# A mixture-of-experts kernel: TensorE's loop over 56 tiles written out

### Which function is being tuned?

```python
x = x + _L0_conv_ref(_ln_c(x), L0_conv_W_weight)   # 32 x 128 x 14 x 14: 5 taps over 8 frames, softmax weights
t = _to_tokens(x)                                  # 6272 tokens of 128 channels
t = t + _L0_ffn_ref(_ln_t(t), L0_ffn_Wr, L0_ffn_W1, L0_ffn_W2)
...
# _L0_ffn_ref: 8 experts, the best 2 for each token
logits = xf @ Wr
probs = softmax(logits); w, idx = top_k(probs, 2)
h = gelu(xf @ w1)              # 128 -> 512
acc + g[:, None] * (h @ w2)    # 512 -> 128
```

### What does the change do?

TensorE's hardware loop becomes a loop of the program that builds the kernel. The 56 tiles stand one behind the other in TensorE's instructions, and counts to wait for are constants. The 16 table values are still read ahead of each 14 tiles. All other engines keep their loops.

```diff
             pe.wait_ge(s_tab, 5)
-            with pe.Fori(0, ITERS) as it:
+            for it in range(ITERS):
                 w = experts(it * UN, UN + AHEAD - 1)
                 for r in range(UN):
                     i = it * UN + r
```

### What did one profiled run look like?

The page is one execution under the profiler, slowest core; times in us unless marked ns, Lnnn a source line. Parts: engine busy times, 40 slices in busy tenths (PEclk is TensorE's granted clock), DMA queues, the critical chain, the costliest instruction groups (busy, mean ns, idle before and its releaser), DMA issues.

```text
span 401.5 us, 9330 instructions
## 1 busy us (share of the span) xinstructions
PE 297.1 (74%) x2960; PEld 274.7 (68%) x2961; DVE 303.7 (76%) x496; ACT 217.6 (54%) x530; POOL 233.7 (58%) x234
## 2 busy tenths in 40 slices
PE   2859995697775563059993969999999889993361
PEld 2739995596765563048993859998999779993240
DVE  0199799899999984989885439898898939893491
ACT  1984175483652735436773537776777647773000
POOL 8000000787788787787777777777777636665000
PEclk9965598577659556559998789999999989998565
DMA  8960000111111136215112333333333312100999
GB/s 260 361 170 2 0 2 0 46 42 47 47 35 46 46 87 154 74 38 155 57 55 63 102 98 103 104 99 100 105 104 98 95 46 73 46 32 7 350 382 223
DMA packets 39110, 39.73 MB, mean 99 GB/s; under 512 B 6112, under 2 KB 32098, under 8 KB 39088
## 3 DMA queue, kind: packets, MB, share of 16 engines
q1 hardware_dynamic: 28624, 21.77, 19.3%
q0 software_dynamic: 7232, 13.10, 9.8%
q10 hardware_dynamic: 3232, 4.59, 3.6%
HBM read 22.08 MB, written 18.27 MB: 100 GB/s over the span
## 4 chain that ended last, share of the span: by engine, by line
PE 42%; DVE 29%; issue 11%; ACT 6%; DMA 5%; POOL 4%; POOLq 0%; SPq 0%; ACTq 0%; DVEq 0%
DVE pr L720 6%; PE ps L521 6%; PE ps L599 5%; PE ps L601 5%; PE ps L600 5%; PE ps L613 5%; PE ps L612 5%; PE ps L614 5%; POOL expert_rows L340 4%; PE ps L588 3%; ACT junk L380 3%; DVE xh L759 2%; DMA big<-expert_rows 2%; DVE x_all L935 2%; DMA convw<-in_L_ffn_Wr 1%
## 5 line engine op out<-in xcount | busy, mean ns | idle before, releaser
L314 POOL DMA_INDIRECT slot_rows<-rows,idx x98 | 116.1, 1184 | 89.2 <-DVE idx L810 59.6
L340 POOL DMA_INDIRECT expert_rows<-pr,xa x112 | 108.9, 972 | 45.2 <-issue 36.8
L911 DVE TENSOR_SCALAR pr<-ps,hscale 128x1024 f16<-128x1024 f32 x57 | 73.2, 1284 | 37.9 <-PE ps L614 35.8
L463 ACT ACTIVATE ps<-ps,zscale 128x1024 f32<-128x1024 f32 x58 | 63.1, 1088 | 31.4 <-PE ps L601 31.0
L612 PE MATMUL ps<-w2hi,pr 128*128 x448 | 79.6, 222 | 0.0
L613 PE MATMUL ps<-w2lo,pr 128*128 x448 | 79.5, 221 | 0.0
L614 PE MATMUL ps<-w2hi,pr 128*128 x448 | 79.5, 221 | 0.0
L913 DVE SCALAR_TENSOR_TENSOR pr<-ps,hscale,pr 128x1024 f16<-128x1024 f32 x57 | 73.2, 1284 | 2.0
L599 PE MATMUL ps<-pr,w1hi 128*128 128x256 f16 x232 | 65.8, 283 | 1.3 <-DVE pr L913 1.0
L521 PE MATMUL ps<-ident,pr 98*128 98x98 f32 x336 | 60.0, 360 | 9.0 <-DVE pr L741 9.0
L601 PE MATMUL ps<-pr,w1lo 128*128 128x256 f16 x232 | 65.7, 283 | 0.0
(11 more groups left out here) (141 smaller groups left out, 423.7 us busy)
## 6 DMA issues: line engine op xcount, KB each, us to landing
xa<-slot_rows SPq DMA_DIRECT2D x59, 130.0 KB, 2.2
big<-expert_rows SPq DMA_DIRECT2D x9, 448.0 KB, 7.4
x_all<-in_x SPq DMA_DIRECT2D x3, 784.0 KB, 13.9
big<-in_L_ffn_W ACTq DMA_DIRECT2D x1, 2048.0 KB, 12.7
out<-x_all SPq DMA_DIRECT2D x4, 490.0 KB, 8.5
expert_rows<-pr,xa POOLq DMA_INDIRECT x112, 2.2
slot_rows<-rows,idx POOLq DMA_INDIRECT x98, 2.6
out<-x_all SPq DMA_DIRECT2D x3, 392.0 KB, 9.6
```

The lines of the kernel that those rows point to most:

```text
L314: nc.gpsimd.indirect_dma_start(slot_dram, bass.IndirectOffsetOnAxis(idx[b][:, j, q:q + 1], 0), rows[b][:, j, q, :], None).then_inc(s_sc[b] ...
L340: nc.gpsimd.indirect_dma_start(y_dram, bass.IndirectOffsetOnAxis(xg[r][:, u, C:C + 1].bitcast(U32), 0), ysb[r][:, u, :], None, bounds_chec ...
L463: nc.scalar.activation(ps_h[k], ps_h[k], ACT.Gelu, scale=zscale[:, 0:1]).then_inc(s_gelu, 1)
L911: TS(hi, ps_h[k], hscale[:, 0:1], None, ALU.mult).then_inc(s_hh, 1)
```

### What were the times without the change?

| | us |
|---|---|
| time, median of 3 runs (401.34 to 403.04) | 401.44 |
| profiled execution: its time | 403.35 |
| profiled execution: its span | 401.5 |
| busy: TensorE, VectorE, GpSimd, ScalarE | 297.1, 303.7, 233.7, 217.6 |
| TensorE's part of the expert stage | 174.4 to 365 |
| one wait of TensorE there for the load of a tile | 7.0 |
| from one `turn` to the next behind each of the three stops that no releaser explains | 4.48, 3.19, 4.5 |
| from one `turn` to the next elsewhere | 2.87 to 2.88 |

### What was expected?

TensorE was taken to set the expert stage's pace, with GpSimd's ceiling near. Idle time of 2.97 and 2.73 us plus about 1.3 us of slow clock after each made 8.3 us saved: 393 us, range 390.5 to 398.

### Faster or slower?

The edit saved 0.62% of the run time.

With TensorE's loop written out the kernel takes 400.56 us (median of 20 runs, 398.75 to 402.12); the kernel before takes 403.06 us beside it (20 runs, 401.34 to 405.22; its first three had given 401.44). The ratio is 0.9938, 95% interval 0.9921 to 0.9955: faster by 2.5 us, 0.6%, and not by the 8 forecast. The profiled execution took 399.77 us, its span is 397.9.

The account below looks back on a forecast made before the run.

Parts of the forecast that it names:

- TensorE sets the pace: Expert stage: TensorE's tiles follow each other at 2.88 us without any wait between them.
- three stops of 8.6 us together: TensorE's stream stops only where a loop body of 14 tiles ends: 3.95, 0.98 and 3.71 us.
- the short stop of 0.98 us: Second loop-body end on TensorE: price of reading 16 table values ahead of 14 tiles, which the change leaves.
- the rest of the long ones: First and third loop-body ends: the jump back, whose code has to be brought in; 2.97 and 2.73 us go.
- The jump's term of the sum: Idle time of TensorE that goes with the jump back at the two long stops: 2.97 and 2.73 us.
- slow clock behind the long stops: Tiles after the first and third stops run at a fallen clock; about 1.3 us after each would go.
- the early part: Before the stops: gains nothing, since tile 15 waits for the first scatter and its load.
- GpSimd's backlog: GpSimd's scatters, 2.56 us a tile from 215.22: 56th tile not before 356.0, so at most 10.7 us gained.
- The way to the slower side: Expert stage: four times the straight code brought in starves TensorE, three stops of 4 us more, 406 us; slower, chance 0.07.

### Why was the prediction wrong?

- **That TensorE sets the pace, with three stops of 8.6 us together: right.** Its tiles follow at 2.87 us before and after, and what shortened the stops shortened the kernel, down to 391.6 us, where GpSimd's pace took over.
- **That the short stop of 0.98 us is the price of the table reads and the rest of the long ones is the jump: this step failed.** The long stops were read as a jump to code that has to be brought in, 2.97 and 2.73 us. The queue that brings in instructions has no packet between 223.3 and 365.0 us in the kernel before, and the three jumps lie in between. The main cause of the small gain is that the long stops are the reads themselves, which the change leaves in place. Of the four reads of 16 values two take 1.1 to 1.2 us and two 3.9 to 4.1, in the kernel before and in the one after alike. With the loop written out the stops were still 3.08, 0.29 and 3.24 us. With the same instructions and only the starts of two blocks moved by 8 bytes, to multiples of 16 (so that each read 18 values and not 16), the long stops fell to 0.76 and 0.79 us and the kernel to 393.2 us. With the quick block moved 8 bytes off, its stop rose from 0.29 to 3.83 us and the kernel to 407.2.
- **The jump's term of the sum was far too large: nearly 3 us at each long stop, where it is 0.5 to 0.9.** The stops shrank by 0.87, 0.69 and 0.47 us; the short one, which was to stay as it was, shrank as well. Where every tile reads its one offset by itself, and no block is read, the kernel took 394.2 us with the loop and 391.6 without: 2.6 us, of which 1.04, 0.69 and 0.75 us can be placed behind the three jumps, against the 2.5 us that the change gave. So the direction of the forecast came out by a small price that the jump does have, and not by the one that was argued.
- **That slow clock behind the long stops would go with them, 1.3 us each: it did not, since they stayed.** After the change the tiles behind them still took 4.56 and 4.44 us by the starts of their turns, the first at a granted clock of 0.76. With the long stops cut to 0.8 us by the blocks' starts, these tiles took 3.01 and 2.91 us, 1.5 us less each: the term was a fair size, hung on the wrong cause.
- **That the early part gains nothing, since a tile there waits for its load: right, nearly.** TensorE came to this wait 0.9 us earlier, stood 7.6 us and not 7.0, and went on 0.4 us earlier.
- **That GpSimd's backlog is a ceiling at 356.0 us for its last tile: right, but not reached.** After the change that scatter started at 364.3. In the kernel with neither blocks nor loop it started at 355.84, with GpSimd never idle for longer than its 0.30 us between pieces. That kernel gained 11.5 us, a little more than the 10.7 that were called the most.
- **The way to the slower side, starving on longer code: it did not happen.** The instruction queue moved 27 packets instead of 11, and no stop came from it. Three stops of 4 us more would by the forecast's own terms have given 405 us (401.4 + 12 - 8.3), not 406.

The trace of before held the answer. The reading of the short stop as reads and of the long ones as reads and a jump took for granted that three reads of 16 values cost the same. The profile's row for the line that reads the table gives their durations, 728 to 4108 ns, and 4.1 us is longer than any of the stops. Also, one loop body runs through the same code each time, so a cost of its jump could hardly have been 3 us twice and 0 once.

### What carries over to other kernels?

A stop that no releaser explains, at the head of a loop, is not the loop's until the sequencer's own instructions there have been looked up one by one, register loads first: ask for their durations and not only for their places. Where repeats of the same code differ, look for what differs in their data or addresses. Read registers in small pieces while work is queued, or start a block where it is quick; the loop may then be written out for what is left, here 0.7 to 1.0 us for each jump back.

### What did the runs show of the hardware?

- A load of 16 values from SBUF into TensorE's registers takes 1.13 to 1.21 us when it starts at a multiple of 16 bytes and 3.88 to 4.15 us when it starts 8 bytes off. With 18 values it is 1.65 and 1.72 us against 4.56. One value takes 0.30 us there. Worked out: 4.1 / 16 and 4.56 / 18 are 0.25 us a value, 1.2 / 4 is 0.30 us for a group of four. That aligned loads go by four values at a time fits these numbers, but only starts 0 and 8 bytes off 16 were run, so the rule itself is not shown.
- The Trainium skill, page "Runtime: NRT & Kernel Launch", section on instruction fetch mechanics, puts register loads at about 200 ns a register even in bulk. It describes them as loads from HBM, and the values here stand in SBUF. The slow blocks here, 0.25 us a value, are near it; the quick ones, 0.07 to 0.08 us a value, are not, and the measurement decides.
- The same section says that a taken branch whose target is not in the current window, of two pages of 16 KiB, has to wait for a fetch. Here the jump goes back over a body of 5.3 such packets (three more bodies took 16 more), and the kernel before has no packet on that queue at any of its three jumps; the measurement decides. With the loop kept and one read for each tile, the jumps cost 1.04, 0.69 and 0.75 us, and a packet is on its way at the first of them alone.
